# Routed feed-forward rows: scattered to their slots and loaded as blocks, instead of gathered block by block

## The edit

GpSimd now writes each tile of 128 normalised rows straight from SBUF to its slots in `xd`, once for each of the two choices: 8 tiles x 2 = 16 indirect stores. SyncE waits for all 16 and then loads the 31 blocks, which are contiguous in `xd`, with 6 direct loads. The inverse list and all that makes it are gone. Slots that no row is written to are filled ahead with rows of `x` (four DRAM to DRAM copies that SyncE issues before the first layer's experts). `xT` has three buffers instead of two, and TensorE transposes two blocks ahead. The waits of the last sum are counted over groups of tiles.

```diff
-RING = 8
-XROWS = 24
+ROWS = 55
+LOADS = ((0, 1), (1, 2), (2, 4), (4, 8), (8, 16), (16, 31))
+FILLS = -(-BLOCKS1 * P // TOK)
+FETCHES = (0, 0, 1, 1, 2, 2, 2, 3)
...
-        xd = nc.dram_tensor("xd", (TOK, DM), F32, kind="Internal").ap()
+        xd = nc.dram_tensor("xd", (BLOCKS1 * P, DM), F32, kind="Internal").ap()
...
 # SyncE, before the first layer's experts
+            for first in range(0, BLOCKS1 * P, TOK):
+                n = min(TOK, BLOCKS1 * P - first)
+                sp.dma_start(xd[first:first + n], x[0:n]).then_inc(ro.consts, 16)
...
-            xv = xd.rearrange("(t p) d -> p t d", p=P)
-            for g in range(2):
-                sp.wait_ge(ln.xn, 4 * 3 + 2 * g + 2)
-                sp.wait_ge(ln.xn_act, 4 * 3 + 2 * g + 2)
-                sp.dma_start(xv[:, 4 * g:4 * g + 4, :], xn[:, 4 * g:4 * g + 4, :]).then_inc(ro.rows, 16)
+            sp.wait_ge(ro.scattered, 16 * 2 * NT)
+            for k, (first, end) in enumerate(LOADS):
+                sp.dma_start(XG[:, first:end, :], xd.rearrange("(b p) d -> p b d", p=P)[:, first:end]
+                             ).then_inc(ro.landed[k], 16)
...
 # GpSimd
-            def gather_rows():
-                pool.wait_ge(ro.rows, 16 * 2)
-                pool.wait_ge(ro.index, 1)
-                for b in range(BLOCKS1):
-                    if b >= RING:
-                        pool.wait_ge(ro.landed[b % RING], 16 * (b // RING))
-                    if b >= XROWS:
-                        pool.wait_ge(ro.xT, b - XROWS + 1)
-                    nc.gpsimd.indirect_dma_start(
-                        out=XG[:, b % XROWS, :], out_offset=None, in_=xd,
-                        in_offset=bass.IndirectOffsetOnAxis(ap=index[:, b:b + 1], axis=0)
-                    ).then_inc(ro.landed[b % RING], 16)
+            def scatter_rows():
+                pool.wait_ge(ro.slots, 1)
+                for g in range(2):
+                    pool.wait_ge(ln.xn, 4 * 3 + 2 * g + 2)
+                    pool.wait_ge(ln.xn_act, 4 * 3 + 2 * g + 2)
+                    for t in range(4 * g, 4 * g + 4):
+                        for k in range(2):
+                            nc.gpsimd.indirect_dma_start(
+                                out=xd, out_offset=bass.IndirectOffsetOnAxis(
+                                    ap=slots[:, k * NT + t:k * NT + t + 1].bitcast(U32), axis=0),
+                                in_=xn[:, t, :], in_offset=None).then_inc(ro.scattered, 16)
...
 # TensorE: token_numbers() is gone; in the loop
-                    if b + 1 < BLOCKS1:
-                        transpose_rows(b + 1)
+                    if b + 2 < BLOCKS1:
+                        transpose_rows(b + 2)
...
 # ScalarE
-                act.wait_ge(ro.rows, 16 * 2)
...
 # VectorE: slotblock, inblock, onehots() and token_index() are gone
-                    dve.wait_ge(ro.landed[t], 16 * (LANDED[t] + 2))
+                    dve.wait_ge(ro.fetched[FETCHES[t]], 16 * 2 * FETCHES.count(FETCHES[t]))
```

More of the change, by code:

```diff
@@ L135, in build, with y_row @@
         COMB = over(begins["qs"], "COMB", [P, NT, 2, DM])
-        shid, ssilu = (over(begins["qb"] + 4 * TOK * k, ("shid", "ssilu")[k], [P, 2, HALF]) for k in range(2))
         shT = [PT[0][:, 0, :], PT[1][:, HP - 1, :]]
-        XG = over(begins["PT_hi"] + 4 * TOK, "XG", [P, XROWS, DM])
-        Y = over(begins["PT_hi"] + 4 * TOK + 4 * XROWS * DM, "Y", [P, BLOCKS1, DM])
-        assert 4 * (XROWS + BLOCKS1) * DM <= 4 * TOK * (2 * HP - 2)
+        XY = over(begins["PT_hi"] + 4 * TOK, "XY", [P, ROWS, DM])
+        XG = XY[:, 0:BLOCKS1, :]
+        assert 4 * ROWS * DM <= 4 * TOK * (2 * HP - 2)
+        def y_row(b):
+            return XY[:, (BLOCKS1 + b) % ROWS, :]
         spare = [begins["vbd_hi"]]
@@ L150, in build @@
         xnT1 = temp("xnT1", [P, NCH, TOK])
-        xT = [temp(f"xT{u}", [P, NCH, P]) for u in range(2)]
+        xT = [temp(f"xT{u}", [P, NCH, P]) for u in range(3)]
         bsilu = [temp(f"bsilu{u}", [P, INTER]) for u in range(2)]
@@ L156, in build @@
         spare[0] = begins["N_hi"]
-        place = temp("place", [P, 2 * NT, P], BF16, 2)
-        owned = temp("owned", [P, 2 * NT, BLOCKS1])
-        tokens = temp("tokens", [P, 2 * NT, BLOCKS1, 2], BF16, 2)
+        shid, ssilu = temp("shid", [P, 2, HALF]), temp("ssilu", [P, 2, HALF])
         lg = temp("lg", [P, NT, E1])
@@ L165, in build @@
         top8, top8i = temp("top8", [P, NT, 8]), temp("top8i", [P, NT, 8], U32)
-        slots, inblock, slotblock = (temp(n, [P, 2 * NT], I32) for n in ("slots", "inblock", "slotblock"))
+        slots = temp("slots", [P, 2 * NT], I32)
         nblocks, base, last, mine = temp("nblocks", [P, E1], I32), temp("base", [P, E1]), temp("last", [P, E1]), temp("mine", [P, E1])
-        owner, index = temp("owner", [P, 1]), temp("index", [P, BLOCKS1], U32)
+        owner = temp("owner", [P, 1])
         ex, pk, ck = temp("ex", [P, NT, E1]), temp("pk", [P, 2, NT]), temp("ck", [P, 2, NT])
@@ L247, in __init__ @@
                 s.consts, s.counters = sem("ro_consts"), sem("ro_counters")
-                s.weights, s.rows = sem("ro_weights"), sem("ro_rows")
+                s.weights, s.scattered = sem("ro_weights"), sem("ro_scattered")
                 s.logits, s.read, s.step = sem("ro_logits"), sem("ro_read"), sem("ro_step")
@@ L251, in __init__ @@
                 s.owner, s.owner_row, s.table = sem("ro_owner"), sem("ro_owner_row"), sem("ro_table")
-                s.onehot, s.token, s.index = sem("ro_onehot"), sem("ro_token"), sem("ro_index")
+                s.slots = sem("ro_slots")
                 s.shifted, s.exp = sem("ro_shifted"), sem("ro_exp")
-                s.landed = [sem(f"ro_landed{k}") for k in range(RING)]
+                s.landed = [sem(f"ro_landed{k}") for k in range(len(LOADS))]
+                s.fetched = [sem(f"ro_fetched{k}") for k in range(max(FETCHES) + 1)]
                 s.xT, s.xT_ev = sem("ro_xT"), sem("ro_xT_ev")
@@ L264, in build @@
         ro = RoutedSems()
-        LANDED = [len(range(k, BLOCKS1, RING)) for k in range(RING)]
+        LOAD_OF = [k for k, (first, end) in enumerate(LOADS) for _ in range(first, end)]
         @block.sync
@@ L341, in _ @@
                 sp.dma_start(WX[:, e, :], ffn1[e]).then_inc(ro.weights, 16)
-            xv = xd.rearrange("(t p) d -> p t d", p=P)
-            for g in range(2):
-                sp.wait_ge(ln.xn, 4 * 3 + 2 * g + 2)
-                sp.wait_ge(ln.xn_act, 4 * 3 + 2 * g + 2)
-                sp.dma_start(xv[:, 4 * g:4 * g + 4, :], xn[:, 4 * g:4 * g + 4, :]).then_inc(ro.rows, 16)
+            sp.wait_ge(ro.scattered, 16 * 2 * NT)
+            for k, (first, end) in enumerate(LOADS):
+                sp.dma_start(XG[:, first:end, :], xd.rearrange("(b p) d -> p b d", p=P)[:, first:end]
+                             ).then_inc(ro.landed[k], 16)
             for b in range(BLOCKS1):
                 sp.wait_ge(ro.y_ev, b + 1)
-                sp.dma_start(yd[b * P:(b + 1) * P, :], Y[:, b, :]).then_inc(ro.stored, 16)
+                sp.dma_start(yd[b * P:(b + 1) * P, :], y_row(b)).then_inc(ro.stored, 16)
             ov = out.rearrange("(t p) d -> p t d", p=P)
@@ L478, in counters @@
             def counters():
-                pool.wait_ge(ro.consts, 16)
+                pool.wait_ge(ro.consts, 16 * (FILLS + 1))
                 nc.gpsimd.memset(onesb[:], 1.0).then_inc(ro.counters, 1)
@@ L511, in gather_results @@
                 for t in range(NT):
-                    pool.wait_ge(ro.landed[t], 16 * LANDED[t])
                     for k in range(2):
@@ L516, in gather_results @@
                             in_offset=bass.IndirectOffsetOnAxis(ap=slots[:, k * NT + t:k * NT + t + 1].bitcast(U32), axis=0)
-                        ).then_inc(ro.landed[t], 16)
+                        ).then_inc(ro.fetched[FETCHES[t]], 16)
             rope_context()
@@ L528, in _ @@
             shared_hidden_lower(0)
-            gather_rows()
+            scatter_rows()
             gather_results()
@@ L926, in owners @@
                                      start=True, stop=True).then_inc(ro.owner_row, 1)
[L928 to L935, removed]
                 def transpose_rows(b):
-                    pe.wait_ge(ro.landed[b % RING], 16 * (b // RING + 1))
+                    pe.wait_ge(ro.landed[LOAD_OF[b]], 16)
                     if b >= 2:
@@ L942, in transpose_rows @@
                         last = nc.tensor.transpose(psum[2 + b % 2][:, c * P:(c + 1) * P],
-                                                   XG[:, b % XROWS, c * P:(c + 1) * P], ident[:])
+                                                   XG[:, b, c * P:(c + 1) * P], ident[:])
                     last.then_inc(ro.xT, 1)
@@ L950, in gate_up @@
                     for c in range(NCH):
-                        last = nc.tensor.matmul(psum[4 + b % 2][:, 0:2 * INTER], xT[b % 2][:, c, :],
+                        last = nc.tensor.matmul(psum[4 + b % 2][:, 0:2 * INTER], xT[b % 3][:, c, :],
```

(19 more changed lines are left out.)

## The computation

```python
def _L1_ffn_ref(x, Wr, bias, Wg, Wu, Wd, sWg, sWu, sWd):      # x: normalised stream
    xt = x.reshape(1024, 256)
    probs = softmax(xt @ Wr.T + bias)
    topk_val, topk_idx = top_k(probs, 2)
    w = topk_val / (topk_val.sum(-1, keepdims=True) + 1e-9)
    g = einsum('th,ehi->tei', xt, Wg); u = einsum('th,ehi->tei', xt, Wu)
    y = einsum('tei,eih->teh', silu(g) * u, Wd)
    routed = einsum('tke,tk,teh->th', one_hot(topk_idx, 16), w, y)
    shared = silu(xt @ sWg) * (xt @ sWu) @ sWd
    return routed + shared
x = x + tanh(g_ffn[1]) * _L1_ffn_ref(_layernorm(x), ...)
```

## Where the time went without the edit

| | before |
|---|---|
| time, median of 3 runs | 562.52 us (559.46 to 564.42) |
| the profiled execution's own time | 559.59 us |
| its span in the profile | 557.7 us |
| mean granted TensorE clock | 0.936 of full speed |
| PE, DVE, ACT, POOL busy | 85%, 67%, 33%, 27% of the span |

### Profiler output for the unedited kernel

The page is one execution under the profiler, slowest core; times in us unless marked ns, Lnnn a source line. Parts: engine busy times, 40 slices in busy tenths (PEclk is TensorE's granted clock), DMA queues, the critical chain, the costliest instruction groups (busy, mean ns, idle before and its releaser), DMA issues.

```text
span 557.7 us, 8688 instructions
## 1 busy us (share of the span) xinstructions
PE 472.2 (85%) x3033; PEld 378.1 (68%) x3033; DVE 373.7 (67%) x877; ACT 185.9 (33%) x386; POOL 148.2 (27%) x140
## 2 busy tenths in 40 slices
PE   5699999999999999999998999989994612999900
PEld 4567766866675899878897888869983411666600
DVE  6979888988987856797777567688539500233423
ACT  3323132313233603333323465646041200455400
POOL 4815101110140001746510121220030775100064
PEclk9799999999999899999999999999997875899965
DMA  8301220221223000011101324408010346211134
GB/s 275 95 11 66 75 76 0 75 75 59 73 73 130 1 2 0 1 42 48 54 21 51 118 102 146 165 2 311 32 45 1 85 114 93 72 62 67 67 119 135
DMA packets 20702, 42.39 MB, mean 76 GB/s; under 512 B 3809, under 2 KB 11233, under 8 KB 20673
## 3 DMA queue, kind: packets, MB, share of 16 engines
q1 hardware_dynamic: 18416, 35.84, 19.1%
q0 software_dynamic: 2256, 6.16, 5.1%
HBM read 35.83 MB, written 6.16 MB: 75 GB/s over the span
## 4 chain that ended last, share of the span: by engine, by line
PE 58%; issue 19%; DVE 11%; POOL 5%; DMA 2%; another core or an unknown queue 2%; ACT 1%; POOLq 0%; SPq 0%; DVEq 0%
PE ps L537 10%; PE ps L539 10%; PE ps L538 10%; PE ps L689 8%; PE ps L951 6%; PE ps L966 3%; POOL COMB L514 2%; POOL probs L409 2%; PE ps L585 2%; PE ps L637 2%; PE ps L595 1%; PE ps L942 1%; DMA W<-attn 1%; PE ps L558 1%
## 5 line engine op out<-in xcount | busy, mean ns | idle before, releaser
L409 POOL TENSOR_TENSOR probs<-probs,rowrec 128x512 f32<-128x512 f32 x28 | 28.6, 1044 | 169.1 <-DVE rowrec L1401 168.9
L951 PE MATMUL ps<-WX,xT 128*128 x124 | 37.6, 428 | 30.2 <-issue 14.8
L537 PE MATMUL ps<-xs_hi,A_hi 128*128 128x512 f32 x128 | 52.7, 412 | 1.5 <-DVE xs_lo L1354 1.5
L1020 ACT ACTIVATE PT_hi<-ps 128x512 fp32r<-128x512 f32 (+1 forms) x64 | 35.4, 604 | 55.3 <-PE ps L595 52.7
L951 PEld LDWEIGHTS ps<-WX,xT 128*128 128x128 f32 x124 | 22.5, 202 | 44.3 <-issue 42.3
L1742 DVE SCALAR_TENSOR_TENSOR bsilu<-bsilu,ps 128x128 f32<-128x128 f32 x31 | 8.9, 288 | 64.4 <-ACT bsilu L1260 33.9
L539 PE MATMUL ps<-xs_hi,A_lo 128*128 128x512 f32 x128 | 50.8, 397 | 0.0
L538 PE MATMUL ps<-xs_lo,A_hi 128*128 128x512 f32 x128 | 50.5, 395 | 0.0
L1363 DVE TENSOR_TENSOR PT_lo<-ps,PT_hi 128x512 fp32r<-128x512 f32 (+1 forms) x64 | 40.9, 686 | 5.4 <-ACT PT_hi L1020 5.0
L537 PE MATMUL ps<-N_hi,PT_hi 128*128 128x256 f32 x128 | 36.4, 284 | 0.0
L504 POOL DMA_INDIRECT XG<-xd,index x31 | 29.8, 961 | 24.3 <-issue 8.5
(11 more groups left out here) (198 smaller groups left out, 1195.9 us busy)
## 6 DMA issues: line engine op xcount, KB each, us to landing
WX<-ffn SPq DMA_DIRECT2D x16, 384.0 KB, 5.8
W<-attn SPq DMA_DIRECT2D x8, 704.0 KB, 4.2
W<-attn SPq DMA_DIRECT2D x8, 672.0 KB, 4.1
W<-attn SPq DMA_DIRECT2D x16, 320.0 KB, 4.4
yd<-Y SPq DMA_DIRECT2D x31, 128.0 KB
WF<-ffn SPq DMA_DIRECT2D x8, 384.0 KB, 4.3
X<-x SPq DMA_DIRECT2D x4, 256.0 KB, 4.9
xd<-qb SPq DMA_DIRECT2D x2, 512.0 KB, 3.2
```

What stands on the lines that cost most here:

```text
L409: nc.gpsimd.tensor_tensor(part, part, rowrec[:, 4 * h:4 * h + 4, :].unsqueeze(3).to_broadcast([P, 4, 2, L]), ALU.mult).then_inc(s.p, 1)
L537: nc.tensor.matmul(dst, lhs[0], rhs[0], start=start, stop=False)
L951: last = nc.tensor.matmul(psum[4 + b % 2][:, 0:2 * INTER], xT[b % 2][:, c, :], WX[:, bass.ds(e, 1), c * 2 * INTER:(c + 1) * 2 * INTER], st ...
L1020: return nc.scalar.activation(dst, src, ACT.Copy)
```

## Measured

Run time went down by 4.4%.

| | before | after |
|---|---|---|
| time, median | 561.55 us (10 runs, 559.46 to 564.42) | 536.24 us (10 runs, 534.04 to 540.41) |
| ratio, 95% interval | | 0.9556 (0.9523 to 0.959) |
| the profiled execution: its time, its span | 559.59, 557.7 us | 539.34, 537.5 us |

The kernel became 25.3 us faster, well over twice the 11 us that were forecast.

A forecast was written before the change was run, and what follows sets the result against it. The prediction took a serial chain (slots, inverse list, gathers, 31 blocks, result gathers) as the bound: first product some 15 us later, blocks at 2.01 us, the thirty-first at 516 against 526.90, about 11 us gained: 551.5 us, range 543 to 564.

The forecast's parts named there:

- Scatters start 0.85 us after the slots, sixteen at 1.26 us, first gate-up product some 28 us after the slots: Ahead of the block loop: scatters from about 426.4 us, sixteen in about 20.5, first gate-up product at about 453.5.
- Afterwards the blocks run freely: In the loop over 31 blocks: after the later start, all blocks can run at 2.01 us each.
- The strongest rival: ScalarE's and TensorE's 23 us of idle time return with stores and loads; end near 574 us; chance of slower 0.14.
- A block costs 2.01 us, nearly all of it TensorE's own work, so transposing two blocks ahead gains next to nothing: In the late block loop: 526.90 - 524.89 = 2.01 us per block, next to no gain from earlier transposes.
- 2 us for a low clock at the start: At the start of the block loop: about 2 us added, moving the thirty-first block from 513.8 to 516.
- VectorE's saved work and the filling copies don't matter: Before the loop: VectorE loses some 6 us, partly hidden behind the shared expert; copies should find the queue idle.

## Looking back

### Why the change gained twice what was forecast

The main cause of the measured gain: the loop over the 31 blocks takes 49.0 us from its first gate-up product to its last, in place of 89.1, and starts 13.2 us later after the slots, since all scatters must land first. The forecast was a gain of 11 us, from the scatters and direct loads alone, and with the old buffering of the loop put back they did bring 11.6 us (551.26 against 562.87 us). The rest comes from transposing two blocks ahead, which the forecast put at next to nothing: without it the changed kernel took 15.0 us more (551.26 against 536.24 us). Behind the 40.1 us stand two things.

**Indirect gathers issued back to back had held the loop back, at ScalarE above all; without them some 28.5 us of idle time are gone.** That is 40.1 us less the 11.5 us of the shorter period. In the kernel before, 31 gathers ran beside the first blocks, and ScalarE's instructions started up to 8.0 us late with nothing recorded that released them:

```profile
464.08 0.38 ACT L1020 ACTIVATE Y<-ps 128x256 f32<-128x256 f32 x1 [4.53 <-PE ps L966]
472.47 0.28 ACT L1260 ACTIVATE bsilu<-ps 128x128 f32<-128x128 f32 x1 [8.00 <-remote]
```

The second of these reads a gate-up product that TensorE had finished at 461.76 us. With 31 gathers put back beside the changed kernel's loop, where nobody waits for them, the kernel took 572.75 us, 36.5 us more. With the same bytes moved by direct loads on the same queue it took 537.1 us, 0.9 us more. Twelve gathers cost 12 us back to back (548.35 us), and nothing when each waited for the one before (536.73 us).

**Transposing two blocks ahead brings 0.38 us per block.** With it alone put into the kernel before, that took 552.95 us, 9.9 us less, since the blocks beside the gathers gain nothing from it. Taken alone out of the changed kernel, it cost 15.0 us: 10.4 in 27 blocks, and 4.6 in the first three, which then ran at the low clock (0.50) to their end.

Point by point:

- *Scatters start 0.85 us after the slots, sixteen at 1.26 us, first gate-up product some 28 us after the slots*: right, and a little long. The first scatter started 0.29 us after them, the scatters followed at 1.27 us, the last landed 2.4 us after its issue and the first load 2.05 us after that; 25.5 us in all.
- *Afterwards the blocks run freely*: right. While 4 MB of direct loads arrived, at 383 GB/s between 462 and 466 us, ScalarE waited at most 1.9 us for a product. The strongest rival, that the idle time comes back with any heavy row traffic, did not come true; the run with direct loads beside the loop shows that traffic alone does not bring it.
- *A block costs 2.01 us, nearly all of it TensorE's own work, so transposing two blocks ahead gains next to nothing*: this is the step that failed: the term put at nothing measured 15.0 us in the changed kernel. A block's own work is 1.63 us. The 1.13 us of the gate-up product in the chain of waits had a weight load in it that no matmul covered, since it had to wait for ScalarE's eviction of the same block; with it out of the way the product takes 0.86 us, and the 0.13 us that TensorE was idle ahead of it are gone too. The profile before told it, but not in the matmul rows: from 480 to 526 us the weight loads of the gate-up product had 13.2 us of idle time ahead of them, 0.57 us for each of 23 blocks. Two blocks ahead the operand is there early, and its load runs under the matmul before.
- *2 us for a low clock at the start*: about 1 us, as the first gate-up product took 2.07 us and the next 1.03. With the old buffering alone restored, which is the loop that the forecast reckoned with, the first three blocks took 9.8 us in place of 6.0 at 2.01 us each, and the clock stayed low up to 464 us. There the low clock was thus 2 us dearer than forecast, and the start 2 us shorter; that the scatters alone gave the forecast gain to within 1 us is in part luck.
- *VectorE's saved work and the filling copies don't matter*: not contradicted. The list's own VectorE instructions add up to 4.8 us, not 6. The queue was not idle for the copies (the DMA engines were 99% busy from 176 to 190 us, with weight loads among them), but TensorE's only recorded wait from 170 to 215 us is 0.7 us in both kernels. The slots ended at 425.6 to 432.1 us in eight profiles, with the copies and without.

The windows show the failed step in another way. In each line follow the busy us of PE and PEld and their instructions. Late in the loop of the kernel before, and of the changed one:

```profile
478.00:528.00 50.00, 46.98 (x223) 33.41 (x222) 18.65 (x72) 25.49 (x73) 0.86 (x1) 0.98 0.19 67
```

```profile
474.00:506.00 32.00, 32.00 (x178) 27.94 (x177) 15.53 (x60) 20.68 (x59) 0.00 (x0) 1.00 0.24 83
```

Matmuls fill 94% before and 100% after, weight loads 67% and 87%: matmul busy time left 6% to be had, where the period fell by 19%; the weight loads showed more room. The Trainium skill, Perfetto Trace Analysis, section Identifying the Most-Contended Engine, says that matmul busy time is no good measure of how near TensorE is to its limit, and names the busy share of the weight loads as one of two to use instead. This trace agrees, by 67% and 87% against 94% and 100%.

Why back-to-back gathers hold ScalarE back stays open. In the run with 31 gathers VectorE once stood idle for 3.28 us with nothing recorded that released it, so the cause need not lie in ScalarE; and the traces can't tell an instruction that came late from a signal that came late. The direct loads differ from the gathers in GpSimd's time per issue as well (0.55 against 0.95 us) and in the order of their rows in DRAM, and no run takes these apart. The Trainium skill, SBUF — State Buffer, section Who interferes with whom, states of the ports into SBUF that "DMA never contends with a compute engine". Here gathers beside a loop put gaps of up to 8.72 us before ScalarE's instructions; no run shows whether by those ports or by another path, so that sentence is no reason to expect that gathers cost the engines nothing.

### What to carry to other kernels

Look for idle time that nothing recorded ends, and ask what ran beside it. A row of indirect gathers beside a compute loop can cost nearly its own length: 36.5 us for 31 gathers that took 38.5 us to issue. Moving the indirection ahead of the loop, with direct loads after it, took that cost away here. So did pacing twelve gathers; 31 of them at 3.1 us apiece would take 96 us, by this estimate longer than the loop. And read the weight loads before calling a matmul loop bound by TensorE: here a stationary operand that was evicted just in time left its load uncovered, and one more buffer with one more block of lead hid it.

### What the runs showed of the hardware that was not expected

- 31 gathers of 128 KB, issued at 1.25 us apiece, moved 108 GB/s at a DMA share of 0.39 and all but stopped ScalarE: 9 instructions in 39 us. Direct loads on the same queue left it alone (64 instructions in the 36 us from 470 to 506 us).
- The effect sets in late: about 5 us after the first gather in the run with 31. The last long gap ended at 506.77 us, where the last gather had been issued at 502.05.
- The clock fell to 0.50 in a stretch with TensorE fully busy: from 383.5 to 387.5 us of the changed kernel's profile, after 4 us at 0.72, fully busy too. In the profile of the kernel before, the like stretch (380 to 384 us) was at 1.00. In windows of 4 us from 376 to 388 us such a fall, to 0.65 or 0.50, stands in four of the eight profiles, all of kernels with the filling copies, and there the slots ended at 428.7 to 432.1 us; in the other two with the copies it is missing, and they ended at 426.6 and 426.9. So the fall goes with slots that come later, and what brings it about is not shown.
